# Expert lists and row gathers four tiles ahead instead of three

### Which function is being tuned?

```python
glog = xf @ Wg + bg
ggates, gidx = _topk_gates(glog, 2)
elog = jnp.einsum('nd,gde->nge', xf, We) + be
egates, eidx = _topk_gates(elog, 4)
...
combine = gw[:, :, None] * ew
y = jnp.zeros_like(xf)
for g in range(G):
    h = jax.nn.gelu(jnp.einsum('nd,edm->enm', xf, W1[g]) + b1[g][:, None, :], approximate=False)
    o = jnp.einsum('enm,emd->end', h, W2[g]) + b2[g][:, None, :]
    y = y + jnp.einsum('end,ne->nd', o, combine[:, g, :])
```

### Which lines change?

Lists are made and rows are gathered for tile t+4 instead of t+3 in the body of tile t. Rows, offsets and list results get four buffers, with four semaphores for the landing of rows; store offsets and gates get eight. The order of the work inside a body stays as it was. Ahead of the loop four lists are made one after another before the second tile's rows are transposed (three before), and four gathers are issued, none of them waiting for a transpose.

```diff
-RING = 4
+RING = 8
+AHEAD = 4
...
-        list_sb = sb("list_sb", [SLOTS, 2, LIST_W])
-        fetch_f = sb("fetch_f", [SLOTS, 2])
-        fetch = sb("fetch", [SLOTS, 2], I32)
+        list_sb = sb("list_sb", [SLOTS, AHEAD, LIST_W])
+        fetch_f = sb("fetch_f", [SLOTS, AHEAD])
+        fetch = sb("fetch", [SLOTS, AHEAD], I32)
...
-        xg = sb("xg", [SLOTS, 2, DIM])
+        xg = sb("xg", [SLOTS, AHEAD, DIM])
...
             make_list(2, 0)
             pe.wait_ge(fetch_ready, 2)
+            make_list(3, 1)
+            pe.wait_ge(fetch_ready, 3)
             pe.wait_ge(xg_ready[1], 16)
-            turn(1)
+            turn(1, 1)
...
                             up(u)
-                            make_list(t + 3, ring_pos(j, 3, 2))
-                            pe.wait_ge(fetch_ready, t + 3)
-                            pe.wait_ge(xg_ready[ring_pos(j, 2, 2)], q * (8 * STEP) + 16 * ((j + 2) // 2 + 1))
-                            turn(ring_pos(j, 2, 2))
+                            make_list(t + AHEAD, ring_pos(j, AHEAD, 2))
+                            pe.wait_ge(fetch_ready, t + AHEAD)
+                            w = ring_pos(j, 2, AHEAD)
+                            pe.wait_ge(xg_ready[w], q * (16 * STEP // AHEAD) + 16 * ((j + 2) // AHEAD + 1))
+                            turn(ring_pos(j, 2, 2), w)
...
-            pool.wait_ge(fetch_ready, 1)
-            gather(0)
-            pool.wait_ge(fetch_ready, 2)
-            gather(1)
-            pool.wait_ge(fetch_ready, 3)
-            pool.wait_ge(xt_done, 1)
-            gather(0)
+            for w in range(AHEAD):
+                pool.wait_ge(fetch_ready, w + 1)
+                gather(w)
...
-                            pool.wait_ge(fetch_ready, t + 4)
-                            pool.wait_ge(xt_done, t + 2)
+                            pool.wait_ge(fetch_ready, t + AHEAD + 1)
+                            pool.wait_ge(xt_done, t + 1)
                             hold()
-                            gather(ring_pos(j, 3, 2))
+                            gather(ring_pos(j, AHEAD, AHEAD))
...
-            read_list(0, 2, first=True)
+            read_list(0, 0, 2, first=True)
+            make_place(2, 0, 4)
             dve.wait_ge(list_done, 2)
-            read_list(1, 4)
-            read_meta(0, 0, 6)
-            make_place(2, 0, 9)
+            read_list(1, 1, 6)
+            make_place(3, 1, 8)
+            dve.wait_ge(list_done, 3)
+            read_list(0, 2, 10)
+            make_place(4, 0, 12)
+            dve.wait_ge(list_done, 4)
+            read_list(1, 3, 14)
             dve.wait_ge(xt_done, 2)
             copy_tokens(1)
-            read_meta(1, 1, 11)
-            dve.wait_ge(list_done, 3)
-            read_list(0, 14)
-            make_place(3, 1, 16)
-            read_meta(0, 2, 18)
+            for tile in range(AHEAD):
+                read_meta(tile % 2, tile, tile, 16 + 3 * tile)
...
-                            dve.wait_ge(list_done, t + 4)
-                            read_list(ring_pos(j, 3, 2), done)
+                            dve.wait_ge(list_done, t + AHEAD + 1)
+                            read_list(ring_pos(j, AHEAD, 2), ring_pos(j, AHEAD, AHEAD), done)
                             dve.wait_ge(xt_done, t + 3)
                             copy_tokens(ring_pos(j, 2, 2))
-                            make_place(t + 4, ring_pos(j, 4, 2), done + 2)
-                            dve.wait_ge(o_ready, t + 2)
-                            dve.wait_ge(o_free[ring_pos(j, 1, 2)], q * (8 * STEP) + 16 * ((j + 1) // 2 + 1))
-                            read_meta(ring_pos(j, 3, 2), ring_pos(j, 3, RING), done + 4)
+                            make_place(t + AHEAD + 1, ring_pos(j, AHEAD + 1, 2), done + 2)
+                            dve.wait_ge(o_ready, t + 1)
+                            dve.wait_ge(o_free[ring_pos(j, 0, 2)], q * (8 * STEP) + 16 * (j // 2 + 1))
+                            read_meta(ring_pos(j, AHEAD, 2), ring_pos(j, AHEAD, AHEAD), ring_pos(j, AHEAD, RING), done + 4)
```

More of the change, by code:

```diff
@@ L297, in vit_moe_program @@
             "place_ready", "list_done", "fetch_ready", "meta_ready", "xt_done", "xt_ready"))
-        xg_ready = [sem(f"xg_ready{u}") for u in range(2)]
+        xg_ready = [sem(f"xg_ready{u}") for u in range(AHEAD)]
         ew1_ready = [sem(f"ew1_ready{u}") for u in range(2)]
@@ L747, in make_list, with turn @@
                 for b in range(NC):
-                    last = mm(ps[:, 4 + u, 0:LIST_W], place[:, u, b], list_col[:, u, b], b == 0, b == NC - 1)
+                    last = mm(ps[:, 5 - u, 0:LIST_W], place[:, u, b], list_col[:, u, b], b == 0, b == NC - 1)
                 last.then_inc(list_done, 1)
-            def turn(u):
+            def turn(u, w):
                 for k in range(KC):
-                    last = pe.transpose(ps[0:DC, 4 + u, k * SLOTS:(k + 1) * SLOTS], xg[:, u, k * DC:(k + 1) * DC], ident)
+                    last = pe.transpose(ps[0:DC, 4 + u, k * SLOTS:(k + 1) * SLOTS], xg[:, w, k * DC:(k + 1) * DC], ident)
                 last.then_inc(xt_done, 1)
@@ L778, in _ @@
             pe.wait_ge(xg_ready[0], 16)
-            turn(0)
+            turn(0, 0)
             pe.wait_ge(xt_ready, 1)
@@ L1097, in _ @@
                                                     o_sb[:, u], None).then_inc(o_free[u], 16)
-            for u in range(2):
-                pool.wait_ge(xg_ready[u], 16)
+            for w in range(AHEAD):
+                pool.wait_ge(xg_ready[w], 16)
             for part in range(2):
@@ L1473, in make_place, with read_list @@
                                   c("slot", TC).unsqueeze(1).to_broadcast(shape), ALU.is_equal).then_inc(place_ready, 1)
-            def read_list(u, done, first=False):
-                l = list_sb[:, u]
-                wait_small(done, dve.tensor_copy(l, ps[:, 4 + u, 0:LIST_W]), 1)
+            def read_list(u, w, done, first=False):
+                l = list_sb[:, w]
+                wait_small(done, dve.tensor_copy(l, ps[:, 5 - u, 0:LIST_W]), 1)
                 if first:
@@ L1482, in read_list, with read_meta @@
                     return
-                wait_small(done, dve.scalar_tensor_tensor(out=fetch_f[:, u:u + 1], in0=l[:, 1:2], scalar=float(TC), in1=l[:, 0:1],
+                wait_small(done, dve.scalar_tensor_tensor(out=fetch_f[:, w:w + 1], in0=l[:, 1:2], scalar=float(TC), in1=l[:, 0:1],
                                                           op0=ALU.mult, op1=ALU.add), 2)
-                dve.tensor_copy(fetch[:, u:u + 1], fetch_f[:, u:u + 1]).then_inc(fetch_ready, 1)
-            def read_meta(u, r, done):
-                l = list_sb[:, u]
+                dve.tensor_copy(fetch[:, w:w + 1], fetch_f[:, w:w + 1]).then_inc(fetch_ready, 1)
+            def read_meta(u, w, r, done):
+                l = list_sb[:, w]
                 spare = c("spare")[:, u:u + 1]
-                wait_small(done, dve.scalar_tensor_tensor(out=store_f[:, u, 0:1], in0=l[:, 3:4], scalar=float(TOKENS), in1=fetch_f[:, u:u + 1],
+                wait_small(done, dve.scalar_tensor_tensor(out=store_f[:, u, 0:1], in0=l[:, 3:4], scalar=float(TOKENS), in1=fetch_f[:, w:w + 1],
                                                           op0=ALU.mult, op1=ALU.add), 1)
@@ L1521, in _ @@
                             t = q * STEP + j
-                            done = q * (STEP * SMALL) + (SMALL * 3 + SMALL * j)
-                            dve.wait_ge(list_done, t + 4)
-                            read_list(ring_pos(j, 3, 2), done)
+                            done = q * (STEP * SMALL) + (SMALL * AHEAD + SMALL * j)
+                            dve.wait_ge(list_done, t + AHEAD + 1)
+                            read_list(ring_pos(j, AHEAD, 2), ring_pos(j, AHEAD, AHEAD), done)
                             dve.wait_ge(xt_done, t + 3)
                             copy_tokens(ring_pos(j, 2, 2))
-                            make_place(t + 4, ring_pos(j, 4, 2), done + 2)
-                            dve.wait_ge(o_ready, t + 2)
-                            dve.wait_ge(o_free[ring_pos(j, 1, 2)], q * (8 * STEP) + 16 * ((j + 1) // 2 + 1))
-                            read_meta(ring_pos(j, 3, 2), ring_pos(j, 3, RING), done + 4)
+                            make_place(t + AHEAD + 1, ring_pos(j, AHEAD + 1, 2), done + 2)
+                            dve.wait_ge(o_ready, t + 1)
+                            dve.wait_ge(o_free[ring_pos(j, 0, 2)], q * (8 * STEP) + 16 * (j // 2 + 1))
+                            read_meta(ring_pos(j, AHEAD, 2), ring_pos(j, AHEAD, AHEAD), ring_pos(j, AHEAD, RING), done + 4)
             dve.memset(zeros[:, 0:1], 0.0).then_inc(tiles_over, 1)
```

### What does the profiler show before the change?

How to read it: one execution, slowest core, us unless ns; L and a number is a source line. 1 busy time by engine, 2 the same in 40 slices (tenths; PEclk the granted TensorE clock), 3 DMA queues, 4 the chain that set the end, 5 groups by cost and what they waited for, 6 DMA issues and landing times.

```text
span 667.7 us, 13819 instructions
## 1 busy us (share of the span) xinstructions
PE 562.4 (84%) x4094; PEld 501.2 (75%) x4094; DVE 384.6 (58%) x1168; ACT 188.9 (28%) x420; POOL 186.1 (28%) x203
## 2 busy tenths in 40 slices
PE   4789999797876269989898999989988999899783
PEld 3576586454545159989898999989988998899783
DVE  2565244688886965555555556545555556466417
ACT  0402222658765102222122222222212222122200
POOL 1060002330522212323233333323323233333302
PEclk9999999999997558989899999989989899899977
DMA  9900000000000137878888889979878798789961
GB/s 182 237 16 1 0 1 1 0 1 9 7 5 18 27 107 194 244 210 238 239 230 239 248 251 257 250 197 247 242 221 250 191 259 255 217 245 249 243 196 39
DMA packets 86337, 104.51 MB, mean 157 GB/s; under 512 B 7148, under 2 KB 70341, under 8 KB 86312
## 3 DMA queue, kind: packets, MB, share of 16 engines
q1 hardware_dynamic: 78498, 89.81, 49.2%
q0 software_dynamic: 6576, 13.48, 7.6%
q10 hardware_dynamic: 1238, 0.91, 0.8%
HBM read 96.49 MB, written 7.69 MB: 156 GB/s over the span
## 4 chain that ended last, share of the span: by engine, by line
PE 45%; DMA 25%; DVE 16%; issue 8%; ACT 4%; SPq 1%; DVEq 0%; POOLq 0%
PE ps L442 41%; DMA xg<-xn_dram,fetch 22%; ACT vu_t L915 2%; PE ps L753 2%; DVE vu_t L1270 2%; DMA pixels<-in_x_dram 1%; DMA picks<-picks_dram 1%; DVE total L1543 1%; DVE e_sb L1286 1%; DVE e_max L1284 1%; DVE e_sb L1259 1%; DVE list_sb L1478 1%; SPq L333 1%; DVE e_max L1257 1%; DVE fetch_f L1483 1%
## 5 line engine op out<-in xcount | busy, mean ns | idle before, releaser
L1059 POOL DMA_INDIRECT xg<-xn_dram,fetch x69 | 66.6, 965 | 156.4 <-DVE fetch L1485 118.8
L442 PE MATMUL ps<-xt,ew_even 96*128 96x128 f32 (+1 forms) x816 | 100.6, 280 | 1.5 <-DVE xt L1432 1.5
L442 PEld LDWEIGHTS ps<-xt,ew_even 96*128 96x128 f32 (+1 forms) x816 | 99.4, 197 | 1.9 <-DVE xt L1432 1.9
L1096 POOL DMA_INDIRECT picks_dram<-o_sb,store x66 | 65.7, 995 | 123.4 <-ACT o_sb L985 123.4
L442 PE MATMUL ps<-xt,ew_odd 96*128 96x128 f32 (+1 forms) x792 | 98.0, 281 | 1.0 <-DVE xt L1432 1.0
L442 PEld LDWEIGHTS ps<-xt,ew_odd 96*128 96x128 f32 (+1 forms) x792 | 97.0, 198 | 1.4 <-issue 1.4
L1472 DVE TENSOR_TENSOR place<-slot_rel,cst 98x1024 bf16<-98x1024 f32 x69 | 84.5, 1225 | 2.4
L985 ACT ACTIVATE o_sb<-ps,gate 128x192 f32<-128x192 f32 x66 | 27.8, 421 | 185.4 <-PE ps L442 179.9
L442 PE MATMUL ps<-ew_odd,ht 128*128 128x192 f32 x396 | 75.6, 344 | 0.0
L442 PE MATMUL ps<-ew_even,ht 128*128 128x192 f32 x396 | 75.1, 343 | 0.0
L967 ACT ACTIVATE ht<-ps 128x512 f32<-128x512 f32 x67 | 40.0, 597 | 107.9 <-PE ps L442 106.6
(11 more groups left out here) (227 smaller groups left out, 728.3 us busy)
## 6 DMA issues: line engine op xcount, KB each, us to landing
ew_even<-in_L_ffn_W_dram SPq DMA_DIRECT2D x67, 576.0 KB
ew_odd<-in_L_ffn_W_dram SPq DMA_DIRECT2D x66, 576.0 KB
picks<-picks_dram SPq DMA_DIRECT2D x16, 294.0 KB
pixels<-in_x_dram SPq DMA_DIRECT2D x21, 112.0 KB, 9.4
w_sb<-in_L_tok_w_dram SPq DMA_DIRECT2D x3, 576.0 KB, 13.5
xg<-xn_dram,fetch POOLq DMA_INDIRECT x69
picks_dram<-o_sb,store POOLq DMA_INDIRECT x66
xn_dram<-hn SPq DMA_DIRECT2D x8, 73.5 KB
```

Of the source, the lines that this page charges most:

```text
L442: return pe.matmul(o, lhs, rhs, start=start, stop=stop)
L1059: pool.indirect_dma_start(xg[:, u], None, xn_dram, bass.IndirectOffsetOnAxis(fetch[:, u:u + 1], 0)).then_inc(xg_ready[u], 16)
L1096: pool.indirect_dma_start(picks_dram, bass.IndirectOffsetOnAxis(store[:, r:r + 1], 0), o_sb[:, u], None).then_inc(o_free[u], 16)
```

### How fast was the old version?

| what | value |
|---|---|
| median of 3 runs | 675.16 us (663.51 to 675.31) |
| the profiled execution: its time, its span | 669.49 us, 667.7 us |
| TensorE busy, share of the span | 562.4 us, 84% |
| VectorE, ScalarE, GpSimd busy | 384.6, 188.9, 186.1 us |
| chain that ended last: TensorE, DMA, VectorE, issue | 45%, 25%, 16%, 8% |
| in it, gathers of rows (xg) | 22% |
| gathers, stores of outputs | 69, 66 |
| mean of one one-hot matrix (L1472) on VectorE | 1225 ns |
| 220 to 240 us, the start of the expert stage: TensorE, VectorE busy | 7.44, 17.62 us |
| DMA, fastest of the 40 slices of the span | 259 GB/s |

### Did it help?

New time over old: 0.9493, so faster.

| | before | after |
|---|---|---|
| median of 4 runs each | 670.27 us (663.51 to 675.31) | 647.76 us (628.86 to 665.57) |
| ratio after / before | | 0.9493, 95% interval 0.9382 to 0.9604 |
| the profiled execution: its time, its span | 669.49 us, 667.7 us | 628.86 us, 627.0 us |

The kernel became 5.1% faster (4.0 to 6.2%). The ratio leaves out disturbed executions, which after the change are the two longest of the four (657.80 and 665.57 us), so that the medians of all lie only 3.4% apart.

A forecast was written before the change was run, and what follows sets the result against it. The prediction took a list-to-gather ring through two bodies to bound the expert loop; 66 tiles times about 0.4 us save 26 us, the start costs 3 us, net 23 us off 675.16 us: 652 us, 638 to 667 us 8 times in 10.

The forecast's parts named there:

- the ring of two bodies: Expert loop: list, gather, transposes, products and next list take 11.3 us per two tiles; over three bodies 3.8 us a tile.
- the start: Ahead of the loop: one more list, and another place and list reading, before the second tile's transposes, estimated at 3 us more.
- the size of the body after the change: Expert loop: 5.35 to 5.4 us a tile expected, about 0.4 us less for each of 66 tiles, 26 us in all.
- short waits for weights: Expert loop after the change: TensorE waiting briefly for weights, replacing some of the waits for rows, within 5.35 to 5.4 us.
- TensorE's own floor: Expert loop: TensorE's transposes and matmuls, 0.42 + 4.84 = 5.26 us a tile, as one of two possible next bounds.
- The DMA engines' floor: Expert loop: loading 1.38 MB a tile at the page's fastest slice, 259 GB/s, would give 5.3 us a tile.
- the body before: Expert loop before the change: 5.77 us a tile, the average of 300 to 500 us.
- The way to the other side: DMA engines, 86% busy, give no higher rate; weights take over the rows' waits; longer start remains: 678 us; slower by over 2%: 0.08.

### Why the time fell by more than predicted

**The main cause.** The gathers now start early enough to land before TensorE needs their rows. Before, transposes, gather, and the transposes of the gathered rows stood like this:

```profile
419.72 0.39 PE L753 MATMUL ps<-cst,xg 128*96 128x128 f32 x2
421.09 0.96 POOL L1059 DMA_INDIRECT xg<-xn_dram,fetch  x1 [1.91 <-DVE fetch L1485]
425.75 0.42 PE L753 MATMUL ps<-cst,xg 128*96 128x128 f32 x2 [0.75 <-DMA xg<-xn_dram,fetch]
```

Each gather was issued when its list had been read and was needed about 3.7 us later by an undisturbed TensorE (issued at 421.09 us, transposes due 5.08 us after those at 419.72 us), but took 4.62 us to land. TensorE stood waiting for rows, 35.0 us between 230 and 640 us. After:

```profile
422.17 0.41 PE L754 MATMUL ps<-cst,xg 128*96 128x128 f32 x2
423.76 0.96 POOL L1063 DMA_INDIRECT xg<-xn_dram,fetch  x1 [2.08 <-DVE fetch L1485]
```

The change starts the gather a tile earlier, 8.6 us ahead of its use (423.76 us for transposes due two bodies of 5.08 us after those at 422.17 us). The waits between 230 and 640 us fall to 4.5 us, none of them behind the first whole up product. From the first up product to the last down product it took 389.96 us before and 337.78 us after. That the lead does it and not the buffers is shown by the kernel with all the added buffers and no more lead: 674.93 us, 1.0% slower than before, with the waits for rows unchanged (24.7 us against 25.4 us between 250 and 580 us). With the lists a tile earlier but the gathers only 5.5 us ahead of their use the gain was 2.9%.

**Right: the ring of two bodies.** The prediction said that list, gather, transposes, down product, up product and next list form a ring of 11.3 us over two tiles, and that a third body takes it off the path. The chain after holds no gather in the loop. The kernel before with only half of each expert's weights loaded, so that less traffic runs beside the gathers, took 634.84 us, 5.5% less, so the ring did bind, and through the landing time.

**Right: the start.** One more list and one more place ahead of the second tile were priced at 3 us; from the first list copy to the first whole up product it grew from 9.58 to 12.91 us, by 3.3 us.

**Wrong: the size of the body after the change.** This is the step that failed. The forecast was 5.35 to 5.4 us a tile, a saving of about 0.4 us times 66, 3.4% in all. The body is 5.08 us in the chain and 5.12 us on average over the loop of the profiled execution, and the fall was 5.1% (4.0 to 6.2%). Both floors that the prediction took were too high, and the 0.1 us of short waits for weights that it put on top of them did not appear in that execution. The medians of all executions do lie 3.4% apart, but none near the median after has a trace, so this agreement does not bear the sum out.

- TensorE's own floor was put at 4.84 + 0.42 = 5.26 us, added from pieces of a chain in which the transposes came behind a wait. Where nothing waits, the chain shows 0.26 us for the pair and 4.82 us for the rest. The pieces of the sum overlap: the next pair began at 430.87 us, while 425.75 + 5.26 is 431.01 us. The trace before already held the right floor, as between 359.82 and 364.90 us, 5.08 us from a pair that did not wait to the next.
- The DMA engines' floor was put at 5.3 us from the fastest slice of the page before, 259 GB/s. That slice was what a waiting kernel asked for, not a limit: the changed kernel draws 272 GB/s in the same stretches. A limit is there nonetheless, and close: with half the down product left out TensorE needs about 4.1 us (an estimate: 5.08 us less half of the 1.95 us from its start at 422.41 us to that of the up product at 424.36 us), yet the body stayed at 5.0 us, the rate at 273 GB/s, and TensorE waited for weights. The Trainium skill, "DMA: Bandwidth & Descriptors", section "Bandwidth", has 425 GB/s for a 16 MB load issued from GpSimd by one core with its neighbour idle; by that the 1.38 MB of a tile would take 3.2 us (an estimate). No run here comes near it with loads of 576 KB and gathers between them (at most 300 GB/s in a fortieth of a span), and the measured 273 GB/s decides.

**Left out: the clock.** The prediction took TensorE's clock for the same before and after. The mean granted clock between 300 and 560 us was 0.97 before and is 1.00 after, and it is 1.00 too in the kernel before with half the weights, where most waits are gone. A matmul of the down product takes 326 ns by the median before and after, but up to 528 ns before and 328 ns after. TensorE was busy 5.32 us a tile between 300 and 560 us before (239.45 us for 45 tiles) and needs 5.08 us now, so the change saved more than the idle time of the waits.

**Wrong by less: the body before.** The prediction took 5.77 us from the middle of the loop; over the whole loop it was 5.91 us, since the first and last tiles took longer (about 6.0 us each). That is 9 us of 66 tiles which the sum left out. Another 17 us are the 0.255 us a tile by which the middle of the forecast, 5.375 us, lay above the 5.12 us measured; with the 26 us forecast they make the 52.2 us of the loop.

**Left out: the end.** The last store landed 6.80 us after its issue, 2.35 us before; with the start and 3.4 us of the stages in front that the change does not touch, the spans of the profiled executions differ by 40.7 us and not by the 52.2 us of the loop.

**The way to the other side did not come:** the prediction's strongest case against the change was that weights would take over every wait that the rows leave. In the profiled execution there is no such wait in the loop. With only half of the weights loaded the changed kernel took 627.85 us (625.29 to 630.76), its bodies the same 5.08 us. With all of them its four executions took 628.86 to 665.57 us, and whether the longer ones waited for weights stays open, as no trace shows them.

### What carries over to other kernels?

Measure the lead of a prefetch in microseconds, from its issue to its first use by an undisturbed consumer, and compare it with the landing time under the traffic that the loop will have: 3.7 us against 4.6 us waited, 5.5 against 5.2 waited at times, 8.6 against 4.9 not once in the loop. More buffers without an earlier issue gave nothing. Take the next floor from a body that nothing held up, not from pieces of a chain behind waits, and do not take the highest rate of a waiting kernel for a limit.

### What did the runs show of the hardware?

A gather of 128 rows, 96 KB, lands in 2.7 us by the median while the DMA engines move 156 GB/s in all (the changed kernel with half the weights), in 4.9 us at 272 GB/s (the changed kernel), and in 6.6 us at 273 GB/s where TensorE waits for the weights (with half the down product left out). The Trainium skill, "DMA: Bandwidth & Descriptors", section "Queues, rings and completion order", says that each DMA engine takes turns between the queues it has work for, a packet at a time; these landings agree in that a gather slows down when the other queue is never empty.

TensorE at 5.08 us and the weights at 5.0 us a tile now lie close together: taking a fifth of TensorE's work away by leaving out half the down product did not shorten the span (627.7 us against 627.0 us in the profiled executions).
